# A two-layer decoder on eight cores: score products on row tiles, attention values in halves, other load queues and another order of weight roundings and rests

## The chip, the cores and the metric

One Trainium2 chip, eight cores; each core works on one batch row, with no exchange between them. The metric is the device time of the slowest core in microseconds. Times are called us throughout.

## The reference

The input x has 8 batch rows of 100 tokens with 256 channels; a context has 361 tokens with 192 channels. Each batch row passes six blocks, each with a layer norm in front and its result added to x:

```
x = x + L0_attn(norm(x))            # 16 heads of 16, no mask
x = x + L0_xattn(norm(x), ctx, mask)
x = x + L0_ffn(norm(x))             # 16 experts of 64, 4 chosen by group, and a shared one of 512
x = x + L1_attn(norm(x))            # causal, with biases
x = x + L1_xattn(norm(x), ctx)      # one head of 256
x = x + L1_ffn(norm(x))             # 8 experts of 704, 2 chosen
```

Everything is float32. Both feed-forwards compute all experts for all tokens and weight them; their products need the full precision.

## The kernel before, in words

One program per core, five instruction streams written out by hand (SP, POOL, ACT, DVE, PE), joined by semaphores. There is no planner: what a stream does next is what stands next in it, and a wait holds up everything behind it on its engine.

*Self attention* (`self_attention(s)`, s = 0 and 1). PE makes four projections (`turned_product`, L1019: keys and queries for heads 0 to 7, then for 8 to 15), banks 0 to 3. The queries go to SBUF by ACT (`qT`). A score product has the queries of 8 heads (128 rows) as one operand; so that a head sees only its own 16 rows, the keys are staged once per head, multiplied with a head mask (`kst`, 128 x 16 x 100). DVE stages heads 0 to 7 (L706, L708), POOL heads 8 to 15 from a copy `k1` (L357). Then come, for groups g of four heads: one score product of 400 columns (L1051; in the second attention with a mask product of the same width ahead of it, L1050), maximum and subtraction on DVE (L715, L717), the exponential on ACT (L478), four transposes on PE (L1059), a copy on ACT (L482), and four value products (L1066), all into bank 7. After all four groups DVE takes the reciprocal of the sums (L739), multiplies (L742) and, in the first, adds to x (L746). In the second, two transposes (L1312), a copy on ACT (L631) and the output projection (L1318) follow. Between the groups PE does work for later (the context keys of the cross attention, L1103) or multiplies zeros (`keep_warm`, L1004).

*Layer norm n* (L657 to L681): statistics on DVE, the inverse deviation on POOL (`inverse_deviation(n)`, L346), normed x on DVE, two transposes on PE (L1009), copies on ACT (L447) and DVE (L681).

*Cross attention 0*: float32 values are split in a rounded part and a rest, both in the fast fp32r format, and the products are made of the parts. POOL stages the split queries for heads 4 to 15 (L396). The key parts are stacked by eight transfers on SP's queue (L305). 16 heads run through scores (L1148, L1149), DVE (L784), ACT (L527, L534), transposes (L1165), value products on column tiles (L1185) and four output projections (L1193).

*Feed-forward f*: its weights come in chunks (3 of 1536 KB for f = 0, 16 of some 1 MB for f = 1) into regions of SBUF; the first four chunks of f = 1 start when x has passed the cross attention, later ones when a region is free (`load_chunk`, L294). Each chunk is cut in pieces (6 or 3). For each piece ACT writes the rounded part (`round_weights`, L457), or POOL does for the pieces in `BY_POOL` (L369), and POOL writes the rest (`rests`, L371), or DVE does for those of `by_dve` (L687). `own` is the list of pieces whose rests are POOL's. PE makes three products for each pair of parts (L1227 to L1229). ACT's order is written as a sequence of `round_weights(f, n)`, each for the next n pieces, between its other work; it waits for the chunk's arrival. POOL's order is a sequence of `rests`. DVE makes the last turned rest of the first feed-forward, `turned_rest(2)` (L946), behind a weight rest of `DVE_STAGE2`.

*Cross attention 1* (L1295 to L1342): the products of the query weights with the context keys (`query_keys`, L1295) and with the query bias (`rowX`, L1301, L1324) don't need x and are placed around the second self attention.

*Loads at the start*: SP issues x, ctx, wkv0, wq0, wo0, mask and the first chunk; ACT issues wqkv0, ident, hmask and causal.

## Time and profile before

| | us |
|---|---|
| median of 3 runs | 156.94 (156.67 to 157.07) |
| the profiled execution | 155.69 |
| its span on core 6, the slowest | 153.9 |
| spans of cores 0 to 7 | 153.5, 152.1, 153.8, 151.0, 153.3, 152.1, 153.9, 151.0 |
| second layer norm's start, core 6 | 23.80 |
| x after the cross attention, start of the addition | 46.86 |
| x after the first feed-forward | 67.81 |
| x after the second self attention | 84.90 |
| x after the second cross attention | 93.85 |
| last addition to x | 151.21 |

The profile is of one execution, on the core that took longest; the five lower times are starts of DVE instructions there. Engines are PE (matmuls), PEld (its weight loads, beside the matmuls), DVE, ACT, POOL and SP. A row of a timeline or a wait is one instruction or several of a line run together; L and a number is the line of the kernel. "Granted clock" is the share of PE's full clock. Ends of matmuls are modelled.

### The profile page before, as it was taken

Reading aid. Unit: us, or ns where it says so; the run is one execution under the profiler, and the core shown is the slowest. Engines: PE = TensorE matmul, PEld = TensorE weight load, DVE = VectorE, ACT = ScalarE, POOL = GpSimd, SP = SyncE. Lnnn points to the kernel's source line nnn. Section 1 sums busy time; section 2 is a strip of 40 time slices with the busy share of each in tenths; the row PEclk is TensorE's granted clock in tenths of the full one; section 3 lists DMA queues with packets and bytes.
Section 4 is the critical chain, followed back from the end, with each engine's and each line's share of the span. In section 5 each row is a group of like instructions: output and inputs, shape, how many; then the busy total and the mean of one; then the engine's idle time right before and its main releaser. Section 6 shows DMA issues by size and latency. Waiting matters only on the chain.

```text
span 153.9 us, 2714 instructions; the slowest of 8 cores (151.0 to 153.9 us)
## 1 busy us (share of the span) xinstructions
PE 138.3 (90%) x934; PEld 110.7 (72%) x938; DVE 85.4 (55%) x231; ACT 94.6 (61%) x204; POOL 106.1 (69%) x100
## 2 busy tenths in 40 slices
PE   6199999999997998989999878999999699989992
PEld 2086685856864676856685544799999599979992
DVE  0425728699864646996751625534434489735231
ACT  2112676599997598967866572453554999754230
POOL 1306126699849999809999572999087699999800
PEclk9956999999999999999999999999999999999999
DMA  4896725999951999989300000004699999800000
GB/s 97 234 269 201 299 77 139 318 260 295 313 179 32 332 328 355 353 299 403 156 4 0 0 0 0 4 0 122 227 357 305 322 312 317 298 0 0 0 4 27
DMA packets 6429, 27.84 MB, mean 181 GB/s; under 512 B 1692, under 2 KB 3024, under 8 KB 4496
## 3 DMA queue, kind: packets, MB, share of 16 engines
q1 hardware_dynamic: 5874, 26.77, 52.4%
q10 hardware_dynamic: 542, 0.90, 2.4%
q8 instruction: 8, 0.13, 0.3%
q14 instruction: 5, 0.04, 0.1%
HBM read 26.82 MB, written 0.10 MB: 175 GB/s over the span
## 4 chain that ended last, share of the span: by engine, by line
PE 59%; DMA 21%; DVE 9%; issue 4%; ACT 3%; POOL 0%; ACTq 0%; SPq 0%; DVEq 0%
DMA w_raw<-ffn_in 17%; PE ps L1227 8%; PE ps L1228 7%; PE ps L1229 7%; DMA ident<-ident_in 4%; PE ps L1051 4%; PE ps L1019 4%; PE ps L1066 3%; PE ps L1165 3%; PE ps L1059 2%; PE ps L1004 2%; PE ps L1185 2%; PE ps L1295 2%; PE ps L1009 2%; PE ps L1257 2%
## 5 line engine op out<-in xcount | busy, mean ns | idle before, releaser
L371 POOL TENSOR_TENSOR w_rest<-w_raw,w_rounded 128x512 fp32r<-128x512 f32 (+2 forms) x55 | 88.5, 1641 | 13.5 <-ACT w_rounded L457 13.3
L457 ACT ACTIVATE w_rounded<-w_raw 128x704 fp32r<-128x704 f32 (+2 forms) x64 | 44.6, 744 | 8.6 <-DMA w_raw<-ffn_in 8.6
L1227 PE MATMUL ps<-w_rounded,xh 128*100 128x352 f32 (+1 forms) x76 | 25.6, 336 | 0.0
L1228 PE MATMUL ps<-w_rest,xh 128*100 128x352 f32 (+1 forms) x76 | 25.4, 334 | 0.0
L1229 PE MATMUL ps<-w_rounded,xl 128*100 128x352 f32 (+1 forms) x76 | 25.3, 333 | 0.0
L1227 PE MATMUL ps<-w_rounded,hiddenTh 128*100 128x256 f32 x56 | 17.0, 303 | 3.1 <-DVE hiddenTl L946 3.1
L936 DVE SCALAR_TENSOR_TENSOR hidden<-sg,comb,ps 100x352 f32<-100x352 f32 x16 | 9.3, 578 | 15.0 <-PE ps L1229 9.8
L1228 PE MATMUL ps<-w_rest,hiddenTh 128*100 128x256 f32 x56 | 15.8, 281 | 0.0
L1229 PE MATMUL ps<-w_rounded,hiddenTl 128*100 128x256 f32 x56 | 15.6, 279 | 0.0
L687 DVE TENSOR_TENSOR w_rest<-w_raw,w_rounded 128x704 fp32r<-128x704 f32 (+1 forms) x11 | 14.3, 1309 | 0.0
L346 POOL TENSOR_TENSOR rstd<-veps,mhalf 100x1 f32<-100x1 f32 x6 | 3.3, 554 | 15.7 <-DVE veps L661 15.7
L946 DVE TENSOR_TENSOR hiddenTl<-ps,hiddenTh 128x300 fp32r<-128x300 f32 (+2 forms) x19 | 8.8, 462 | 9.5 <-ACT hiddenTh L562 9.2
L1229 PEld LDWEIGHTS ps<-w_rounded,xl 128*100 128x100 f32 x76 | 12.5, 164 | 0.8
L1228 PEld LDWEIGHTS ps<-w_rest,xh 128*100 128x100 f32 x76 | 12.5, 165 | 0.7
L1227 PEld LDWEIGHTS ps<-w_rounded,xh 128*100 128x100 f32 x76 | 12.5, 164 | 0.7
L553 ACT ACTIVATE sg<-ps 100x352 f32<-100x352 f32 (+1 forms) x17 | 8.0, 468 | 7.9 <-PE ps L1229 7.9
L1227 PEld LDWEIGHTS ps<-w_rounded,hiddenTh 128*100 128x100 f32 x56 | 9.2, 164 | 4.0 <-DVE hiddenTl L946 3.9
L562 ACT ACTIVATE hiddenTh<-ps 128x300 fp32r<-128x300 f32 (+2 forms) x19 | 7.8, 409 | 5.3 <-PE ps L1257 5.3
L1004 PE MATMUL ps<-idle 128*128 128x512 bf16 x29 | 9.7, 451 | 1.3 <-DVE idle L753 1.2
L527 ACT ACTIVATE pX<-pX,mx 100x361 f32<-100x361 f32 x16 | 9.5, 598 | 0.5 <-DVE mx L784 0.5
L1228 PEld LDWEIGHTS ps<-w_rest,hiddenTh 128*100 128x100 f32 x56 | 9.3, 166 | 0.0
L1229 PEld LDWEIGHTS ps<-w_rounded,hiddenTl 128*100 128x100 f32 x56 | 9.2, 165 | 0.0
(182 smaller groups left out, 260.4 us busy)
## 6 DMA issues: line engine op xcount, KB each, us to landing
w_raw<-ffn_in SPq DMA_DIRECT2D x12, 1088.0 KB, 8.0
w_raw<-ffn_in SPq DMA_DIRECT2D x3, 1536.0 KB, 9.4
w_raw<-ffn_in SPq DMA_DIRECT2D x4, 960.0 KB, 6.9
wqkv<-wqkv_in ACTq DMA_DIRECT2D x1, 768.0 KB, 6.4
wqkv<-wqkv_in SPq DMA_DIRECT2D x1, 768.0 KB
wq<-wq_in SPq DMA_DIRECT2D x1, 512.0 KB
wo<-wo_in SPq DMA_DIRECT2D x1, 512.0 KB
wkv<-wkv_in SPq DMA_DIRECT2D x1, 384.0 KB, 9.3
```

Of the source, the lines that this page charges most:

```text
L371: pool.tensor_tensor(rest[f][s][:, cols], raw[f][s][:, cols], rounded[f][s][:, cols].bitcast(F32), ALU.subtract).then_inc(weights[f].rest_ ...
L457: act.activation(rounded[f][s][:, cols], raw[f][s][:, cols], ACT.Copy).then_inc(weights[f].rounded, 1)
L527: act.activation(pX[:, h % RING, 0:S], pX[:, h % RING, 0:S], ACT.Exp, scale=-1.0, bias=mx[:, h:h + 1], accum_out=sm[:, h:h + 1]).then_inc( ...
L553: act.activation(gate if f == 0 and c > 0 else sg[c % len(sg)][:, 0:F.W], gate, ACT.Silu).then_inc(q.silu, 1)
L562: act.activation(hiddenTh[c % 2][:, 0:n, :], ps[:, turned_bank(f, c), 0:n * T], ACT.Copy).then_inc(q.hT, 1)
L687: dve.tensor_tensor(rest[1][s][:, cols], raw[1][s][:, cols], rounded[1][s][:, cols].bitcast(F32), ALU.subtract) \
L936: dve.scalar_tensor_tensor(h, sg[c % len(sg)][:, 0:F.W], comb[:, e:e + 1], up, ALU.mult, ALU.mult) \
L946: dve.tensor_tensor(hiddenTl[c % 2][:, 0:n, :], ps[:, turned_bank(f, c), 0:n * T].rearrange("p (b t) -> p b t", b=n), hiddenTh[c % 2][:, 0 ...
L1004: pe.matmul(ps[:, bank, :], idle[:, 0:128], idle[:], start=True, stop=True)
L1227: pe.matmul(out, lh, rh, start=start, stop=False)
L1228: pe.matmul(out, lh, rl, start=False, stop=False)
L1229: return pe.matmul(out, ll, rh, start=False, stop=stop)
```

## The change

What it does, edit by edit:

1. Keys are staged by `parity` (128 x 2: even or odd head) as `kst` [128, 2, 2, 100], two instructions of 200 columns on DVE and none on POOL. A score product takes 32 rows (two heads) and 200 columns; four of them, on rows 0, 32, 64 and 96, into banks 0 to 3, replace two products over 128 rows. Three projections come before the first scores. Projections are in banks 4 to 7.
2. The value products of heads 0 to 7 and 8 to 15 go to two banks; reciprocal, multiplication, addition (first), transpose, copy and projection (second) run by halves.
3. The four mask products of the second attention are made once, ahead of layer norm 3, and the scores are added to them.
4. SP issues x, wqkv0, waits for x, then wq0, wo0, mask, causal and the first chunk; ACT issues ident, hmask, and behind its first table ctx and wkv0. Ten warming matmuls at the start instead of eight.
5. POOL: the second inverse deviation, the mask and the causal copies come ahead of its first weight rest; six pieces are rounded by POOL instead of two; two rests more stand behind the query staging, and one fewer ahead of the third inverse deviation. DVE's three weight rests of the first feed-forward go to POOL. ACT's roundings follow.
6. Cross attention 0: the first two output projections come one head later in PE's order, `x0_turned_reciprocal(2)` one head sooner in DVE's.
7. The row product (L1301) with its copy moves from ahead of layer norm 3 to behind the second self attention's projection, and the product with `ones` (L1324) behind `query_keys(1)` and a value product, so that all stand ahead of layer norm 4's transposes.

The core of the diff:

```diff
-        BY_POOL = [(1, 0), (1, 1)]
+        BY_POOL = [(0, 3), (0, 4), (0, 5), (1, 0), (1, 1), (1, 2)]
-        DVE_STAGE2 = [(2, 0), (2, 1), (2, 2)]
+        PROJECTED = (4, 5, 6, 7)
+        CONTEXT_KEY_BANKS = (4, 0)
+        CONTEXT_VALUE_BANKS = (4, 2, 3)
+        ATTENDED = (7, 2)
...
@@ sync
             sp.dma_start(x[:], x_in).then_inc(ld.x, 16)
-            sp.dma_start(ctx[:, :, 0:S], ctx_in).then_inc(ld.kv0, 16)
-            sp.dma_start(wkv0[:], wkv0_in).then_inc(ld.kv0, 16)
+            sp.dma_start(wqkv0[:], wqkv0_in).then_inc(ld.w0, 16)
+            sp.wait_ge(ld.x, 16)
             for dst, src in ((wq0, wq0_in), (wo0, wo0_in)):
                 sp.dma_start(dst[:], src).then_inc(ld.x0, 16)
             sp.dma_start(mask[:], mask_in.partition_broadcast(T)).then_inc(ld.x0, 16)
+            sp.dma_start(causal[:], causal_in).then_inc(ld.const, 16)
...
@@ gpsimd
-            stage_keys(0)
+            for marks in (...): pool.memset(marks, MARK).then_inc(pool_made.marks, 1)
+            inverse_deviation(1)
+            pool.wait_ge(ld.x0, 16 * 3)
+            pool.tensor_scalar(mbias[:], mask[:], -1.0, -FMAX, ALU.add, ALU.mult).then_inc(x0.mbias, 1)
...
             rests(0, own[0][:1])
-            inverse_deviation(1)
-            rests(0, own[0][1:3])
...
-            rests(0, own[0][3:9])
+            rests(0, own[0][1:9])
...
-            rests(0, own[0][9:11])
+            rests(0, own[0][9:10])
             inverse_deviation(2)
-            rests(0, own[0][11:])
+            rests(0, own[0][10:])
             rests(1, own[1][:4])
             inverse_deviation(3)
             rests(1, own[1][4:6])
-            stage_keys(1)
...
-            rests(1, own[1][12:14])
+            rests(1, own[1][12:15])
             inverse_deviation(5)
-            rests(1, own[1][14:])
+            rests(1, own[1][15:])
@@ scalar
-            act.dma_start(wqkv0[:], wqkv0_in).then_inc(ld.w0, 16)
             act.dma_start(ident[:], ident_in).then_inc(ld.ident, 16)
             act.dma_start(hmask[:], hmask_in).then_inc(ld.hmask, 16)
-            act.dma_start(causal[:], causal_in).then_inc(ld.const, 16)
...
             table(ACT.Exp)
+            act.dma_start(ctx[:, :, 0:S], ctx_in).then_inc(ld.kv0, 16)
+            act.dma_start(wkv0[:], wkv0_in).then_inc(ld.kv0, 16)
...
             self_attention(0, lambda: rounded_keys(0))
-            round_weights(0, 4)
...
             context_values(1)
-            round_weights(0, 1)
+            round_weights(0, 2)
...
             turned_x(3)
-            x1_query_keys(1)
             round_weights(1, 2)
             act.wait_ge(scaled.biases, 1)
-            self_attention(1)
+            self_attention(1)
+            for k in range(KD):
+                act.wait_ge(att[1].aT_mm, k + 1)
+                act.activation(attnT[:, k, :], ps[:, 5, T * k:T * k + T], ACT.Copy).then_inc(att[1].aT_evac, 1)
             round_weights(1, 1)
-            act.activation(attnT[:], ps[:, 5, 0:KD * T], ACT.Copy).then_inc(att[1].aT_evac, 1)
+            x1_query_keys(1)
             round_weights(1, 3)
@@ vector
-                for g in range(GROUPS // 2): stage_keys(g)
+                for m in range(KD): stage_keys(m)
...
+                for half in range(2):
+                    dve.wait_ge(a.pv_mm, 2 * half + 2)
+                    dve.reciprocal(rinv[:, heads], o[:, :, HD]).then_inc(a.rec, 1)
...
-                    for c, j in DVE_STAGE2[:1]:
-                        weight_rest(c, j)
                     turned_rest(2)
-                    for c, j in DVE_STAGE2[1:]:
-                        weight_rest(c, j)
@@ tensor
+                def scores(m, pair):
+                    pe.wait_ge(a.staged, m + 1)
+                    pe.wait_ge(a.q_evac, m + 1)
+                    if m == 1:
+                        pe.wait_ge(a.sub, pair + 1)
+                    for i in (2 * pair, 2 * pair + 1):
+                        rows = slice(32 * i, 32 * i + 32)
+                        pe.matmul(ps[0:T, i, 2 * T * m:2 * T * m + 2 * T], qT[rows, m, :], kst[rows, m].rearrange("p two t -> p (two t)"),
+                                  start=s == 0, stop=True, skip_group_check=True).then_inc(a.s_mm, 1)
...
+                for u in range(3):
+                    projection(u)
+                scores(0, 0)
+                scores(0, 1)
+                projection(3)
...
+                scores(1, 0)
                 turn(0)
+                scores(1, 1)
+                pe.wait_ge(a.v_evac, 1)
                 fill[0]()
-                pe.wait_ge(a.v_evac, 1)
                 for g in range(1, GROUPS):
                     turn(g)
                     values(g - 1)
                     fill[g]()
+                if s == 1:
+                    turn_attended(0)
                 values(GROUPS - 1)
+                if s == 1:
+                    project_attended(0)
+                    keep_warm(1, 1)
+                    turn_attended(1)
+                    keep_warm(2, 1)
+                    project_attended(1).then_inc(a.wo_mm, 1)
...
+            pe.wait_ge(x0.kl, 1)
             x0_context_values(0)
...
-                if h in (H - 3, H - 2):
-                    x0_project(h - (H - 3))
+                if h == H - 2: x0_project(0)
+            x0_project(1)
             x0_values(GROUPS - 1)
...
+            pe.wait_ge(pool_made.causal, 2)
+            for bank in range(BANKS):
+                pe.matmul(ps[0:T, bank, 0:HG * T], identR[:], causalR[:].rearrange("p h t -> p (h t)"), start=True, stop=True)
-            query_keys(0, 2)
+            query_keys(0, 4)
+            layer_norm(3)
+            keep_warm_split(5)
+            turned_x(3)
+            self_attention(1, [lambda: keep_warm(2, 7), lambda: keep_warm(2, 4), lambda: keep_warm(2, 4), lambda: keep_warm(1, 4)])
             for k in range(KD):
                 last = pe.matmul(ps[0:1, 3, 0:S], bqkx[:, 0, k:k + 1], kX[:, k, :], start=k == 0, stop=k == KD - 1)
-            layer_norm(3)
-            self_attention(1, [lambda: None, lambda: keep_warm(1, 1), lambda: keep_warm(1, 1), lambda: keep_warm(1, 1)])
+            query_keys(1, 0)
+            context_values(1, 4, wkvx).then_inc(x1.v_mm, 1)
             pe.wait_ge(x1.m_evac, 2)
             pe.matmul(ps[0:T, 3, 0:S], ones[:], rowX[:], start=True, stop=False)
-            query_keys(1, 0)
-            context_values(1, 4, wkvx).then_inc(x1.v_mm, 1)
             layer_norm(4)
```

## Rows read from the trace of the kernel before

**Rows 1.** The page: busy time by engine; GB/s moved in 40 equal slices
```profile
PE 138.3 (90%) x934; PEld 110.7 (72%) x938; DVE 85.4 (55%) x231; ACT 94.6 (61%) x204; POOL 106.1 (69%) x100
...
GB/s 97 234 269 201 299 77 139 318 260 295 313 179 32 332 328 355 353 299 403 156 4 0 0 0 0 4 0 122 227 357 305 322 312 317 298 0 0 0 4 27
```

**Rows 2.** The chain that ended last, core 6: start us, us, what
```profile
15.51 0.67 PE ps L1051 x2
...
21.91 0.65 PE ps L1066 x8
22.59 0.27 DVE rinv L739
...
47.70 10.63 DMA w_raw<-ffn_in
...
63.40 2.11 issue
...
68.98 1.31 PE ps L1301 x4
...
84.79 0.78 PE ps L1324 x2
...
86.98 0.86 PE ps L1029 x4
```

**Rows 3.** Timeline, core 6, start to first softmax: start, us, engine, line, [idle before <-releaser]
```profile
5.36 0.43 DVE L657 BATCH_NORM_STATS2 stats<-x 100x6 f32<-100x256 f32 x1 [4.23 <-DMA x<-x_in]
...
7.56 0.60 PE L1009 MATMUL ps<-ident,xn 100*128 100x100 f32 x2 [3.15 <-DMA ident<-ident_in]
...
8.80 3.58 PE L1019 MATMUL ps<-xnT,wqkv 128*128 128x100 f32 x16
...
10.90 1.06 DVE L706 TENSOR_TENSOR kst<-ps,hmask 128x400 f32<-128x400 f32 x2 [2.45 <-DMA hmask<-hmask_in]
...
13.74 0.57 DVE L715 TENSOR_REDUCE mx<-ps 100x4 f32<-100x400 f32 x1 [1.79 <-PE ps L1051]
```

**Rows 4.** Timeline, core 7, the same places
```profile
7.56 2.00 PE L1019 MATMUL ps<-xnT,wqkv 128*128 128x100 f32 x16
...
10.27 0.57 DVE L715 TENSOR_REDUCE mx<-ps 100x4 f32<-100x400 f32 x1 [0.72 <-PE ps L1051]
```

**Rows 5.** Core 6 from 8 to 12 us: busy us of PE, PEld, DVE, ACT, POOL, clock, DMA, GB/s
```profile
8.00:12.00 4.00, 4.00 (x19) 3.58 (x17) 1.32 (x3) 0.76 (x3) 0.04 (x1) 0.50 0.95 285
```

**Rows 6.** DMA issues of the first 20 us: KB each, us to landing
```profile
w_raw<-ffn_in SPq DMA_DIRECT2D x1, 1536.0 KB, 16.5
wqkv<-wqkv_in ACTq DMA_DIRECT2D x1, 768.0 KB, 6.4
...
wkv<-wkv_in SPq DMA_DIRECT2D x1, 384.0 KB, 9.3
```

**Rows 7.** The chain, cross attention, value products
```profile
37.73 0.65 PE ps L1185 x24
```

**Rows 8.** The chain, cross attention, a late projection
```profile
43.43 0.46 PE ps L1193 x2
```

**Rows 9.** Timeline of POOL, 34 to 39 us and 49 to 66 us
```profile
34.06 3.77 POOL L371 TENSOR_TENSOR w_rest<-w_raw,w_rounded 128x512 fp32r<-128x512 f32 x3
37.78 0.61 POOL L369 CAST w_rounded<-w_raw 128x512 fp32r<-128x512 f32 x1
...
49.31 0.56 POOL L346 TENSOR_TENSOR rstd<-veps,mhalf 100x1 f32<-100x1 f32 x1
49.84 15.00 POOL L371 TENSOR_TENSOR w_rest<-w_raw,w_rounded 128x512 fp32r<-128x512 f32 x11
```

**Rows 10.** Waits of ACT, 52 to 60 us: us in total, times, longest
```profile
ACT w_rounded L457 <- DMA w_raw<-ffn_in: 1.9, 2, 1.1
```

**Rows 11.** Core 7 from 62 to 68 us, columns as in rows 5
```profile
62.00:68.00 6.00, 5.63 (x20) 3.10 (x20) 4.32 (x11) 1.77 (x3) 2.17 (x3) 0.72 0.98 338
```

**Rows 12.** Timeline of POOL, late chunks of the second feed-forward
```profile
121.50 24.05 POOL L371 TENSOR_TENSOR w_rest<-w_raw,w_rounded 128x704 fp32r<-128x704 f32 x12 [1.43 <-ACT w_rounded L457]
```

168 lines of the change are left out of this document (74 added, 94 removed).

## The prediction

> **What bounds the kernel now.** I read the page first. TensorE (PE) is busy 90% of the span, POOL 69%, ACT 61%, DVE 55% [rows 1]; no share of that kind says what a change in one stage is worth, so the chain of waits in order of time came next [rows 2]. The reader is to see three things in it. From the first projection to 22.57 it is TensorE from end to end: the first self attention waits for nobody, its matmuls are the path, and DVE's three steps follow. Ahead of that it is a transfer, the identity, for which TensorE waits 3.15 us [rows 3]. In the first feed-forward stage it is a chunk of expert weights (10.63 us), then DVE, with 2.11 us in which nothing is shown. And from 84.79 to 87.84 it is TensorE again, with matmuls that have nothing to do with the next layer norm but stand in front of its transposes.
>
> Then the start by instruction [rows 3]: the layer norm starts at 5.36, when x lands; the projections run from 8.80 and take 3.58 us; DVE waits 2.45 us for the head mask; the first softmax starts at 13.74. Core 7 of the same execution takes 2.00 us for the same projections and has its first softmax 2.71 us behind their start, where core 6 needs 4.94 [rows 4]. The granted clock tells why: half of full speed, the lower level of 1.2 GHz, in core 6 from 8 to 12 us [rows 5]. TensorE of core 6 was idle between 4.4 and 7.56, behind the warming matmuls. The time is that of the slowest core, so the cores with a late and cold start count, and core 6 is one of them. Last, the transfers of the first 20 us: wqkv 6.4 us to landing, wkv 9.3, the first chunk 16.5 [rows 6].
>
> **The change, part by part** (us; minus is faster; core 6 throughout).
>
> *Start.* x shares its queue with wqkv0 alone, the identity and the mask go first on the other, and wq0, wo0 and the chunks behind them wait for x. By 6.0 us some 0.88 MB had moved (97 GB/s for 3.85 us and 234 for 2.15 [rows 1]); x, wqkv0, identity and mask are 0.94 MB, so wqkv0 lands by about 6.4, or 7.1 if it takes its 6.4 us as before. The 0.37 MB of the first 3.85 us hold x, identity and mask (0.17 MB) twice over, where nothing but wqkv0 moves beside them; I take 3.9 us for x's landing instead of 5.36. From there to the first projection the row needs 3.44 us (5.36 to 8.80), so 7.2 us: -1.6. Bounds: 0 (wqkv0 lands at 8.8) and -2.5 (x a microsecond sooner yet, wqkv0 by 6.3). The two more warming matmuls end at 5.5, before the transposes.
>
> *Clock.* The gap in which TensorE idles shrinks from 3.1 us to about 0.3. Between the two cores the cold clock and the mask make 2.2 us up to the first softmax [rows 4]. I take half of it, -1.2, since some core of the eight will still be cold for a part; bounds 0 and -2.5.
>
> *First self attention.* One 400-column score product costs 0.67 us in two instructions (15.51), four make 2.68. Each becomes two products of 200 columns on different rows of the array; alone these cost the same 0.67, overlapped 0.33. That tiles of the array do overlap shows in the cross attention: 24 instructions of 100 columns on column tiles in 0.65 us [rows 7], where 16 of 100 columns on the whole array take 2.00 [rows 4], so 24 would take 3.0. So -1.34, as TensorE is the path. Around these column tiles 0.08 us of issue is shown; with three blocks of row tiles per attention, two switches each, I give back 0.4. The values in two halves shorten what comes behind the last value matmul: 0.27 + 0.43 + 0.43 [rows 2] on 256 columns become some 0.2 + 0.25 + 0.25 on 128; -0.45. Together -1.4. What is late next is the softmax on DVE, 8 passes of 0.57 and V, 5.0 us: it starts some 2 us behind the projections and leaves the last values 1.8 to 2.5 us later, close to TensorE's own end.
>
> *Context loads.* ctx and wkv0 are now issued behind ACT's table load, about 2.2 us later. If they keep their 9.3 us, wkv0 lands at 13.4, and TensorE stands in order before the context keys at about 12: +1.4, bound; with wqkv0 no longer beside them 0. I take +0.3. The waits of these products for V's copy and for the key rests are met.
>
> *Cross attention.* Its two late projections move one place back, the second between values(2) and values(3), where TensorE is the path; before, they stood in front of transposes: 0.46 for the one [rows 8], less a little, +0.35. ACT's one more rounding before the loop costs below 0.1, covered by its wait for DVE of 0.46.
>
> *Layer norm 2 and first feed-forward.* POOL comes late with the deviation already: asked for at 48.16, begun at 49.31 [rows 9]. It now rounds six pieces itself (0.61 each more) and moved two rests behind the query staging. From the staging's end at 34.06: two rests of 1.26, six pairs of 1.92, 1.15 for the router, one rest of 1.25, so 50.5 against 48.5 needed: layer norm 2 comes 0.9 later than before, relative to x. That is mostly covered: ACT waits there 1.9 us in two pieces for weight chunks [rows 10], and those start with x, not with the norm. DVE loses its three weight rests; the first stood in front of the last turned rest for 2.11 us [rows 2], and TensorE behind it for 1.1. -1.1 for that, +0.6 for TensorE's later start through the gates: -0.5. Bounds -1.7 and +0.4. On cores like 7, where the clock is at its lower level for a part of 62 to 68 us, 0.72 in the mean [rows 11], it is worth 1.7 more, but they are not the slowest. POOL reaches layer norm 3 at 67.9, needed 68.9: it is in time by 1.0.
>
> *Second self attention.* Before layer norm 3 the row product (1.31) goes, mask products (4 of 0.2) come: -0.15, as TensorE was only that late. The attention is TensorE's path again, from 71.14 to 82.05: four mask products (0.76) and half the scores (1.34) leave, 0.85 of warming matmuls and 0.4 of switches come: -0.85. The halved tail (transposes, copy, projection of the first half in advance) takes some 2.4 instead of the 3.2 us from 82.09 to 85.32: -0.8. Then the bill: the row product of 1.31 now stands behind the projection, in front of layer norm 4's transposes, where the chain has TensorE already (0.78 + 1.41 + 0.86 while the normed x is ready at 87.17, 0.5 earlier). All of it lies on the path: +1.25. ACT's order (rowX, three roundings, mX) ends at the same time. Together -0.55.
>
> *The rest.* Second feed-forward: POOL has three rests more and the two staging products less, is idle for 3.84 us before the late chunks, and late loads hang on down products as before: 0.
>
> Sum: -1.6 - 1.2 - 1.4 + 0.3 + 0.35 - 0.5 - 0.55 = -4.6. The profiled execution took 155.69 (span 153.9, 1.8 around it), so 151.1; the median of the runs is 1.25 above that execution: 152.3.
>
> **The rivals.**
> - *More than that* (0.15): the clock is full before the projections in all cores, x lands near 3, and no switch costs anything: 1.3 + 0.5 + 0.4 more, 150.1. For it: core 7's start. [...]
> - *Late loads take the front's gain* (0.12): the same 4.1 MB move in the first 21 us whatever the order; wkv0 at 13.4 stops TensorE for 1.4, the first chunk (landed at 21.2 [rows 6]) stops ACT's rounding before the queries, 0.9 more: 154.3.
> - *The row tiles don't overlap* (0.10), so that this part does not do what it says: 1.34 back in each attention, 155.0.
> - *POOL becomes the bound, slower than before* (0.08). From the staging to layer norm 3 it has 17 rests of 1.26, six copies with 0.66, four wide rests of 1.65: 32.0 us with 1.0 to spare. Late in the kernel, beside DVE and ACT, 12 rests of 704 columns take 24.05 us, 2.00 each [rows 12]: 1.21 times as long as those. At that rate it is 6.7 - 1.0 = 5.7 late at layer norm 3, and the kernel comes to 158.0. It decides where the pieces run 17% slower, (4.6 + 1.0) / 32. Against: in 49.84 to 64.84, as crowded, the eleven pieces keep that pace [rows 9].
> - *Gains and costs cancel* (0.03).
>
> **How the numbers follow.** The forecast as summed has 0.52. 152.3 is its value; the range 149.6 to 155.2 takes in the two rivals above it, and below it the half of what start, clock, switches and feed-forward could give more. The measurement can tell 0.3%, 0.47 us. Faster: 0.52 + 0.15 + 0.12 + 0.10 = 0.89; the same 0.03; slower 0.08.
>
> **What would show it.** In the profile after: layer norm 0 at 3.9, projections at 7.2; the second layer norm's start near 19 instead of 23.80; score pairs whose starts lie 0.1 apart, not 0.17; no wait of TensorE for ctx; DVE's wait for the deviation in layer norm 2 about 2 us; the last down product of the first feed-forward without a wait; from the second attention's last projection to the transposes 4.3 us instead of 3.0. A projection start after 8.5, or a wait of DVE for POOL at layer norm 3, would make the prediction wrong.

## The result, and the profile after

| | us |
|---|---|
| median after | 164.46 (164.43 to 165.34, 4 executions) |
| median before, same chip | 156.81 (156.08 to 157.07, 4 executions) |
| ratio | 1.052, 95% interval 1.045 to 1.060: slower |
| forecast | 152.3 (149.6 to 155.2) |
| profiled execution after | 164.43, span 162.3 on core 4 |

The time is not spread over the kernel, and not over the cores. This is the table of cores of the profiled execution (span, mean granted clock), the first rows to read:

```profile
core 0: 148.3 us, clock 1.000
core 1: 155.8 us, clock 0.967
...
core 4: 162.3 us, clock 0.916
core 5: 162.0 us, clock 0.916
```

Core 0 runs the same program 14 us faster than core 4, and faster than any core of the profiled execution before (151.0 to 153.9). Six executions after were listed; in each of them one to three cores, not always the same ones, have 160.8 to 163.6 us at a mean clock of 0.906 to 0.926, and the others 147.0 to 156.3. Of 592 core spans of the kernel before that were taken beside the experiments below, one is over 158. A kernel's time is that of its slowest core, so one such core is the whole loss.

TensorE of cores 4 and 0, timeline from the first transposes, columns as in [rows 3]:

```profile
5.43 0.54 PE L1005 MATMUL ps<-ident,xn 100*128 100x100 f32 x2
5.77 1.03 PE L995 MATMUL ps<-idle 128*128 128x512 bf16 x2
9.07 1.96 PE L1015 MATMUL ps<-xnT,wqkv 128*128 128x100 f32 x12 [2.27 <-DMA wqkv<-wqkv_in]
10.96 1.00 PE L1046 MATMUL ps<-kst,qT 32*100 32x200 f32 x8
```
```profile
5.43 0.38 PE L1005 MATMUL ps<-ident,xn 100*128 100x100 f32 x2
5.65 0.60 PE L995 MATMUL ps<-idle 128*128 128x512 bf16 x2
7.45 1.55 PE L1015 MATMUL ps<-xnT,wqkv 128*128 128x100 f32 x12 [1.20 <-DMA wqkv<-wqkv_in]
8.99 0.72 PE L1046 MATMUL ps<-kst,qT 32*100 32x200 f32 x8
```

Three things are to be seen. The transposes are 2.1 us sooner than in [rows 3]: x landed at 3.0 to 3.6 on all cores. Then TensorE waits for wqkv0, on all eight cores, 0.77 to 2.88 us; the projections start at 7.04 to 9.63. And the same two warming matmuls take 1.03 us on core 4 and 0.60 on core 0, so core 4 is at the lower level, 1.2 GHz, there. What follows on core 4 (busy us of PE, PEld, DVE, ACT, POOL, granted clock, DMA share, GB/s):

```profile
10.00:12.00 2.00, 2.00 (x15) 1.31 (x14) 0.57 (x2) 0.25 (x1) 0.00 (x0) 0.51 1.01 313
...
16.00:20.00 4.00, 4.00 (x19) 2.58 (x17) 2.07 (x4) 1.29 (x3) 0.00 (x0) 0.50 0.62 255
20.00:24.00 4.00, 4.00 (x19) 3.34 (x21) 0.54 (x1) 1.56 (x4) 0.00 (x0) 0.50 0.12 47
...
34.00:36.00 2.00, 2.00 (x16) 1.63 (x16) 0.62 (x2) 1.50 (x5) 0.85 (x1) 1.00 0.52 123
```

TensorE is busy without a gap and stays at 0.50 through the whole first self attention and beyond it, to 33.9 us. The longest stretch of that kind before, at the start, was core 6's, from 7.3 to 14.1 us ([rows 5] shows 8 to 12 of it). A core that stays at the lower clock through an attention is called trapped below. Layer norm 1 starts at 28.91 on core 4, at 19.19 on core 0. Core 5 is the same; cores 1, 2, 3 and 6 were at the lower level too, but rose at 12.9 to 16.5.

The stages between, from start to start of the layer norms, on cores at the full clock:

| stage | before | after |
|---|---|---|
| projections of the first attention to layer norm 1 | 12.49 (core 7) | 11.74 (cores 0 and 7) |
| layer norm 1 to 2 | 23.5 | 24.45 |
| layer norm 2 to 3 | 20.8 to 21.0 | 19.15 to 19.2 |
| layer norm 3 to 4 | 17.09 | 16.6 |
| layer norm 4 to 5 | 9.02 | 10.48 |
| layer norm 5 to the end of the last addition | 56.2 to 57.4 | 55.8 to 57.6 |

Core 7 after, recorded at 1.00 too, took 26.41 from layer norm 1 to 2, and is left out of that row. Cores 1 to 5, which drop to 0.50 behind layer norm 2 (between 50 and 66 us), need 20.7 for layer norm 2 to 3; before, three cores did so at 62 to 70 us and lost 1.1 in the next stage.

Layer norm 2 waits for POOL, as forecast: on core 2 DVE's wait is 1.39 us, and POOL comes from a rest to the deviation without a pause (compare [rows 9]):

```profile
48.40 1.27 POOL L366 TENSOR_TENSOR w_rest<-w_raw,w_rounded 128x512 fp32r<-128x512 f32 x1
49.63 0.57 POOL L350 TENSOR_TENSOR rstd<-veps,mhalf 100x1 f32<-100x1 f32 x1
...
50.23 0.61 DVE L656 TENSOR_SCALAR xn<-ps,rstd 100x128 f32<-100x128 f32 x2 [1.39 <-POOL rstd L350]
```

And behind the second self attention the row product (L1328) stands in TensorE's order, core 0 (in [rows 2] it stood ahead of layer norm 3, L1301):

```profile
78.79 1.38 PE L1328 MATMUL ps<-kX,bqkx 128*1 128x361 f32 x4
80.10 1.48 PE L1316 MATMUL ps<-kX,wqxT 128*128 128x361 f32 x4
81.42 1.03 PE L1025 MATMUL ps<-wkvx,ctx 96*128 96x256 f32 x4
82.38 0.85 PE L1334 MATMUL ps<-rowX,ones 1*100 1x361 f32 x2
83.15 0.39 PE L1005 MATMUL ps<-ident,xn 100*128 100x100 f32 x2
```

### The profile page after: what moved, and what is told of

Read it like the earlier page. It is cut to its first block, busy times and chain, and to the rows that moved or that the text cites. A ratio compares the mean times of both kernels' runs of the same rounds, so it can differ in the third digit from the quotient of the medians.

```text
span 162.3 us, 2768 instructions; the slowest of 8 cores (148.3 to 162.3 us)
## 1 busy us (share of the span) xinstructions
PE 149.2 (92%) x960; PEld 117.9 (73%) x964; DVE 84.4 (52%) x234; ACT 92.4 (57%) x199; POOL 110.5 (68%) x103
## 4 chain that ended last, share of the span: by engine, by line
PE 65%; POOL 13%; DMA 9%; DVE 6%; issue 3%; ACT 2%; SPq 0%; DVEq 0%; ACTq 0%
PE ps L1244 11%; PE ps L1245 11%; PE ps L1246 11%; POOL w_rest L366 7%; DMA wqkv<-wqkv_in 5%; DMA w_raw<-ffn_in 5%; PE ps L1062 5%; PE ps L1118 3%; PE ps L1025 3%; PE ps L1015 3%; PE ps L1274 3%; PE ps L1054 3%; POOL w_rounded L364 2%; PE ps L1046 2%; PE ps L995 2%
## 5 line engine op out<-in xcount | busy, mean ns | idle before, releaser
L366 POOL TENSOR_TENSOR w_rest<-w_raw,w_rounded 128x704 fp32r<-128x704 f32 (+2 forms) x58 | 93.9, 1651 | 6.5 <-ACT w_rounded L448 6.0
L448 ACT ACTIVATE w_rounded<-w_raw 128x704 fp32r<-128x704 f32 (+2 forms) x60 | 42.4, 751 | 6.6 <-DMA w_raw<-ffn_in 6.6
L1244 PE MATMUL ps<-w_rounded,xh 128*100 128x352 f32 (+1 forms) x76 | 26.2, 345 | 0.0
L1245 PE MATMUL ps<-w_rest,xh 128*100 128x352 f32 (+1 forms) x76 | 26.1, 344 | 0.0
L1246 PE MATMUL ps<-w_rounded,xl 128*100 128x352 f32 (+1 forms) x76 | 26.0, 342 | 0.0
L1245 PE MATMUL ps<-w_rest,hiddenTh 128*100 128x256 f32 x56 | 15.7, 281 | 0.0
L1246 PE MATMUL ps<-w_rounded,hiddenTl 128*100 128x256 f32 x56 | 15.7, 281 | 0.0
L1246 PEld LDWEIGHTS ps<-w_rounded,xl 128*100 128x100 f32 x76 | 12.9, 170 | 1.0
L1244 PEld LDWEIGHTS ps<-w_rounded,xh 128*100 128x100 f32 x76 | 12.9, 169 | 0.9
L995 PE MATMUL ps<-idle 128*128 128x512 bf16 x31 | 11.3, 482 | 1.4 <-DVE idle L743 1.2
L672 DVE TENSOR_TENSOR w_rest<-w_raw,w_rounded 128x704 fp32r<-128x704 f32 x8 | 11.4, 1426 | 0.0
```

What stands on the lines that cost most here:

```text
L366: pool.tensor_tensor(rest[f][s][:, cols], raw[f][s][:, cols], rounded[f][s][:, cols].bitcast(F32), ALU.subtract).then_inc(weights[f].rest_ ...
L448: act.activation(rounded[f][s][:, cols], raw[f][s][:, cols], ACT.Copy).then_inc(weights[f].rounded, 1)
L672: dve.tensor_tensor(rest[1][s][:, cols], raw[1][s][:, cols], rounded[1][s][:, cols].bitcast(F32), ALU.subtract) \
L995: pe.matmul(ps[:, bank, :], idle[:, 0:128], idle[:], start=True, stop=True)
L1244: pe.matmul(out, lh, rh, start=start, stop=False)
L1245: pe.matmul(out, lh, rl, start=False, stop=False)
```

## The experiments

Sixteen kernels, in four groups; each group shared a chip and the runs of the kernel before. "Core mean" is the mean span over all cores of all executions listed (of before beside it), which tells small gains apart where the slowest core hides them, but compares only within a group or by its difference to before; "over 158" counts spans of single cores.

| kernel | median us (range) | ratio to before, 95% | core mean, before | over 158 |
|---|---|---|---|---|
| e1_warm_gap | 156.78 (155.46 to 162.61) | 0.998 (0.993 to 1.003) | 152.0, 153.1 | 1 of 80 |
| e2_full_rows | 157.67 (156.89 to 158.55) | 1.006 (1.003 to 1.010) | 153.0, 153.1 | 0 of 80 |
| e3_before_new_loads | 157.14 (156.32 to 158.72) | 1.002 (0.998 to 1.005) | 153.0, 153.1 | 0 of 88 |
| e4_after_old_loads | 165.92 (164.62 to 166.72) | 1.054 (1.046 to 1.062) | 155.5, 153.1 | 14 of 40 |
| e5_row_as_fill | 155.31 (154.5 to 164.43) | 0.986 (0.981 to 0.992) | 150.8, 153.5 | 1 of 32 |
| e6_projections_back | 156.52 (155.62 to 157.59) | 0.996 (0.992 to 0.999) | 152.6, 153.5 | 0 of 88 |
| e7_no_fills | 155.95 (155.23 to 156.55) | 0.990 (0.986 to 0.994) | 151.8, 153.5 | 0 of 64 |
| e8_three_together | 155.19 (154.13 to 159.22) | 0.985 (0.977 to 0.993) | 150.6, 153.5 | 0 of 32 |
| e9_three_and_pool | 159.00 (151.63 to 172.63) | none | 150.6, 153.0 | 3 of 48 |
| e10_pool_early | 158.76 (155.73 to 161.67) | none | 151.9, 153.0 | 2 of 32 |
| e11_full_rows_first | 156.47 (155.73 to 157.59) | 1.001 (0.996 to 1.006) | 152.3, 153.0 | 0 of 80 |
| e12_e9_dense_first | 159.39 (153.73 to 159.99) | none | 150.1, 153.0 | 0 of 32 |
| e13_before_rests | 154.72 (153.25 to 155.29) | 0.983 (0.975 to 0.990) | 151.0, 153.0 | 0 of 32 |
| e14_best_rows | 153.96 (153.79 to 156.61) | 0.979 (0.971 to 0.987) | 150.2, 153.0 | 0 of 32 |
| e15_dense_only | 156.33 (155.53 to 172.28) | 0.998 (0.994 to 1.001) | 152.7, 153.0 | 4 of 80 |
| e16_before_rests_loads | 155.54 (155.22 to 159.55) | 0.992 (0.988 to 0.995) | 150.8, 153.0 | 0 of 80 |

### What holds a core at the lower clock: e1 to e4, e11, e15

**e1_warm_gap**

```diff
             layer_norm(0)
-            keep_warm(2, 0)
+            keep_warm(10, 0)
```

> The changed kernel with ten warming matmuls instead of two between the first layer norm's transposes and the first projection. Theory A (TensorE's idle wait of 0.8 to 2.9 us for wqkv0 is what sends the clock to its lower level, and that is the loss): hardly any core falls before the projections, no core stays at the lower level to 33 us, slowest span 151 to 153, time about 153 to 155 (0.98 of the kernel before). Theory B (a core, once at the lower level, is kept there by the score products on row tiles): fewer cores fall, but one that does still ends near 161; time 155 to 164, depending on the execution. Theory C (where wqkv0 lands has nothing to do with it): as the changed kernel, 164.

156.78: 7.7 us gone with eight matmuls on zeros. In the profiled execution all cores started the projections at the full clock and no core was at the lower level before 48 us. One core in 80 was over 158 (160.5, in the execution of 162.61). So the loss is the clock, and the idle stretch ahead of the projections is what mostly brings it about. Closing that gap makes the trap rare, it doesn't abolish it: of the 296 core spans of e1 and of e5 to e8 below, which all have the ten matmuls, three were over 157. One of them was profiled, core 2 of e8 (157.1): it had no wait ahead of its projections, went down at 16.5 us, inside the attention, and stayed at 0.50 to 26.4.

**e2_full_rows**

```diff
-  ... qT[rows, m, :], kst[rows, m].rearrange(...)
+  ... qT[:, m, :], kst[:, m].rearrange(...)
```

> The changed kernel with each score product over all 128 rows of the array instead of 32 (same 16 instructions of 200 columns per attention; the sums then mix the heads, so the attention's values are not the reference's). Costs 0.09 us more per instruction where the row tiles overlap: 16 x 0.09 = 1.4 per attention, 2.8 in all. Theory B: the clock rises again within the first self attention as in the kernel before (by about 16 us), no span over 157, time 156 to 158. Theory A: the cores at the lower level stay, time 164 to 167.

157.67, no core in 80 over 156.4. The gap is still there, and cores still fall, but they rise again within the score products. Core 1, TensorE, and the clock in the same stretch:

```profile
8.68 2.63 PE L1015 MATMUL ps<-xnT,wqkv 128*128 128x100 f32 x12 [2.18 <-DMA wqkv<-wqkv_in]
11.11 2.13 PE L1046 MATMUL ps<-kst,qT 128*100 128x200 f32 x8
13.07 0.58 PE L1015 MATMUL ps<-xnT,wqkv 128*128 128x100 f32 x4
```
```profile
10.00:12.00 2.00, 2.00 (x10) 1.91 (x9) 0.45 (x2) 0.25 (x1) 0.00 (x0) 0.50 1.04 317
12.00:14.00 2.00, 2.00 (x13) 1.85 (x13) 1.37 (x3) 0.31 (x2) 0.00 (x0) 0.92 0.77 223
```

The kernel's values are wrong with it, as the sums mix the heads, but the instructions are the same. The edit changes the rows that a score product takes, and with them the time of the block: the first eight take 1.40 us from start to start on core 0, at the full clock, where they took 0.66. So theory B, as stated, stands: behind a fall, products on 32 rows don't bring the clock back, the same products on 128 rows do. Of the 2.8 us that the full rows were expected to cost, the two attentions show 0.64 and 0.72.

**e3_before_new_loads**: the kernel before with change 4 alone.

```diff
             sp.dma_start(x[:], x_in).then_inc(ld.x, 16)
-            sp.dma_start(ctx[:, :, 0:S], ctx_in).then_inc(ld.kv0, 16)
-            sp.dma_start(wkv0[:], wkv0_in).then_inc(ld.kv0, 16)
+            sp.dma_start(wqkv0[:], wqkv0_in).then_inc(ld.w0, 16)
+            sp.wait_ge(ld.x, 16)
...
-            act.dma_start(wqkv0[:], wqkv0_in).then_inc(ld.w0, 16)
...
+            act.dma_start(ctx[:, :, 0:S], ctx_in).then_inc(ld.kv0, 16)
+            act.dma_start(wkv0[:], wkv0_in).then_inc(ld.kv0, 16)
...
-            keep_warm(8, 0)
+            keep_warm(10, 0)
```

> The kernel before with the new load queues and order alone (SP: x, wqkv0, wait for x; ACT: ident, hmask, ctx and wkv0 behind its table) and the two warming matmuls more. Theory A: wqkv0 lands at 7 to 9.5, TensorE waits 1 to 3 us for it at the same place, and a core stays at the lower level to 33 us: time 162 to 166. Theory B: the clock falls on some cores before the projections but rises by 16 us, as the score products are of 400 columns on all rows: time 155 to 158.

157.14, the same as before. The load order alone neither gains nor traps. TensorE waits 0.38 to 3.05 us for wqkv0 here too and the projections start at 7.11 to 9.54, as in the changed kernel; six cores fell between 8 and 12 us, and all rose by 16. x's earlier landing comes to nothing, since wqkv0 lands later.

**e4_after_old_loads**: the changed kernel with the loads of before, that is e3's diff the other way round; only the ten warming matmuls at the start stay.

> The changed kernel with the loads of the kernel before (SP: x, ctx, wkv0 first and no wait for x; ACT: wqkv0, ident, hmask, causal). Theory A (load order): layer norm 0 back at 5, the time falls to 154 to 156. Theory B (row tiles): the idle stretch ahead of the transposes is back, some core falls and stays at the lower level through the first self attention: time 162 to 165.

165.92, 14 cores of 40 over 158. That settles theory A: the queue of wqkv0 is not the cause. An idle stretch of either kind ahead of the projections will do, the wait for wqkv0 or the one for the identity, and the kernel before had the second [rows 3].

**e11_full_rows_first**

```diff
+  operands = (qT[:, m, :], kst[:, m]) if s == 0 else (qT[rows, m, :], kst[rows, m])
```

> The changed kernel (two warming matmuls before the projections as in it), with score products over all 128 rows in the first self attention alone; the second keeps its row tiles (the first attention's values are then not the reference's). If it is the row tiles of the first attention that keep a core at the lower clock: no core over 158, time 155.5 to 157, and 0.7 less than e2_full_rows. If row tiles in the second attention matter as well, or something else: cores over 158 stay, 160 to 165.

156.47, no core over 156. Layer norm 3 to 4 is 16.62 again where e2 has 17.34 (both on cores at the full clock): row tiles in the second attention are worth 0.72 us and don't trap there, in this kernel.

**e15_dense_only**

```diff
                 scores(0, 1)
+                if s == 0:
+                    keep_warm(3, 7)
                 projection(3)
```

> The changed kernel with three warming matmuls of 512 columns inside the first self attention, behind its first score products, and nothing else. If it is dense work that was missing behind the fall: a core that falls rises again by 16 to 20 us, no core over 158, time 155.5 to 157.5. If it takes more than that (or the place matters): cores over 158 in some runs, time 160 to 165.

In nine of ten executions no core was over 154.9; in the tenth all four cores of one die took 158.1 to 170.2 at clocks down to 0.79, which is another thing than the trap (one to three cores, 0.91) and which I can't explain. One execution of e9 is of that kind (172.63, two cores at 160.7 and 170.5 with 0.814 and 0.776). In the profiled execution seven cores fell and all rose by 16 us. So three dense matmuls behind the first score products lift a core that fell, where the eight ahead of the projections keep it from falling; the ratio to before is 0.998 in both, and the three cost 0.56 us at the full clock (12.20 in e12 and 11.65 in e9 from the projections to layer norm 1).

### Where the rest of the forecast went: e5 to e8

All on top of e1. **e5_row_as_fill**

```diff
-  [lambda: keep_warm(2, 7), lambda: keep_warm(2, 4), lambda: keep_warm(2, 4), lambda: keep_warm(1, 4)]
+  [lambda: keep_warm(2, 7), lambda: row_product(0), lambda: row_product(1), lambda: keep_warm(1, 5)]
```

> As e1_warm_gap (changed kernel, ten warming matmuls ahead of the projections), with the row product's two halves in place of two pairs of warming matmuls in the second self attention, and gone from in front of layer norm 4's transposes. If the row product is the cost of that stage as the trace says: layer norm 4 to layer norm 5 falls from 10.48 to 9.1 to 9.2 us; layer norm 3 to 4 grows by 0 to 0.5 (each half 0.69 in place of 0.43); 0.9 to 1.3 less than e1_warm_gap in all. If something else was late there: 10.48 stays.

Layer norm 4 to 5: 8.97 on all eight cores; layer norm 3 to 4: 17.4 (16.6 in e1). A group takes 1.82 us where it took 1.43, and there are two, so the attention gives back 0.8 of the 1.5. Core mean 1.2 less than e1, and some 1.5 less by its difference to before. One core of 32 was at 162.3 with a clock of 0.916, as the trapped cores of the changed kernel.

**e6_projections_back**

```diff
-                if h == H - 2:
-                    x0_project(0)
                 if h % HG == 3 and h > HG:
                     x0_values(h // HG - 1)
-            x0_project(1)
+                if h in (H - 3, H - 2):
+                    x0_project(h - (H - 3))
```

and `x0_turned_reciprocal` at `h % HG == 2` throughout.

> As e1_warm_gap, with the first cross attention's projections and reciprocal in the order of the kernel before. If the new order costs what the trace shows (0.6 for a projection between two value blocks and 0.35 for a late wide reciprocal): layer norm 1 to 2 falls from 24.43 to 23.5 on every core, and as POOL is then 0.9 later for layer norm 2 relative to it, between 0 and 0.9 of that is left at the end. If POOL's six rounded pieces are what made the cross attention longer: 24.4 stays.

Layer norm 1 to 2 is 23.7 on six of eight cores: 0.75 of the 0.95 is this edit's, so POOL's six pieces are not the cause. But layer norm 2 to 3 grew on five cores to 21.4 to 23.1, with the clock at 0.50 between 48 and 56 us: TensorE waits longer for POOL's deviation (1.80 us on core 4, 1.23 on core 1 of e1), and falls. Core mean 0.5 more than e1, though the two groups ran on different chips (before: 153.5 and 153.1).

**e7_no_fills**

```diff
-            keep_warm_split(5)
+            keep_warm(1, 5)
...
-  [lambda: keep_warm(2, 7), lambda: keep_warm(2, 4), lambda: keep_warm(2, 4), lambda: keep_warm(1, 4)]
+  [lambda: None] * 4
```

> As e1_warm_gap, with none of the seven warming matmuls between the groups of the second self attention and one in place of the eight narrow ones ahead of it. If these stand on TensorE's path: layer norm 3 to 4 falls from 16.6 to 15.2 to 15.6 us at the full clock. If they are what keeps the clock: the clock is at its lower level between 70 and 80 us on some cores and the stage takes 17 or more there.

Both halves of the expectation came true. On cores 2 and 5 layer norm 3 to 4 is 15.2. The other six fall to the lower level between 74 and 84 us: three of them take 16.4 to 16.6, three 17.3 to 17.7, and these three need 11.0 to 11.4 for layer norm 4 to 5. Core 0:

```profile
72.00:76.00 4.00, 3.84 (x33) 2.67 (x32) 3.86 (x8) 3.33 (x7) 4.00 (x3) 1.00 0.57 235
76.00:80.00 4.00, 4.00 (x31) 3.84 (x31) 0.77 (x4) 1.69 (x4) 4.00 (x4) 0.67 0.00 0
80.00:84.00 4.00, 3.78 (x9) 1.43 (x9) 1.10 (x4) 0.77 (x2) 1.70 (x2) 0.50 0.00 0
```

So the fills cost 1.4 us (16.6 against 15.2), and they are the price of row tiles there: what I had counted as saved on the score products is spent on them.

**e8_three_together**: e6's diff, and

```diff
+  [lambda: None, lambda: row_product(0), lambda: row_product(1), lambda: None]
...
+            keep_warm(1, 5)
```

> The three together on top of e1_warm_gap (row product as two fills, the other fills gone, projections back): if the costs are separate, layer norm 1 to 2 at 23.5, 3 to 4 at 15.7 to 16.0, 4 to 5 at 9.1, together 2.2 to 3.2 less than e1_warm_gap, so 153.5 to 154.6, which is 0.98 to 0.985 of the kernel before. If POOL decides layer norm 2, 0.9 of it is not there: 154.5 to 155.5.

155.19. The stages are 23.7, 16.6 and 8.97; the middle one was expected at 15.7 to 16.0. Layer norm 2 to 3 is 21.4 to 22.9 on six cores: POOL again. The profiled execution was the slowest of the four, 159.22, by core 2's fall inside the first attention that e1 tells of.

### POOL, and what a trap can look like later: e9, e10, e12

**e10_pool_early** (on e1) and **e9_three_and_pool** (on e8):

```diff
-            rests(0, own[0][1:9])
+            rests(0, own[0][1:8])
...
-            rests(0, own[0][9:10])
             inverse_deviation(2)
-            rests(0, own[0][10:])
+            rests(0, own[0][8:])
```

> As e8_three_together, with one of POOL's rounded pieces and two of its rests moved from ahead of layer norm 2's deviation to behind it (3.2 us of POOL). If POOL's lateness is what took the 0.75 of the projections back: layer norm 2 waits no more for POOL, layer norm 2 to 3 falls from 20.0 to 22.8 to about 19 to 20 on every core, no core falls to the lower clock at 48 to 56 us, and the time is 1 to 2.5 less than e8: 153 to 154.5. If the rests then come too late for the down products or for layer norm 3: layer norm 2 to 3 stays above 20.

> As e1_warm_gap with that POOL edit alone: layer norm 1 to 2 unchanged at 24.4 (if POOL's rounded pieces are not its cause), layer norm 2 to 3 shorter by 0.5 to 1.2; time 155 to 156.3.

The stage did what was expected: layer norm 2 to 3 is 19.26 to 19.35 on all eight cores of both, and none was at the lower level there; layer norm 1 to 2 stays at 24.4 in e10. The time did not. In one execution of e9 all cores took 147.9 to 149.5, 151.63 us in all, the fastest execution of this study; in the other five at least one was at 155.9 or more. Core 3 of the profiled one shows why:

```profile
66.00:68.00 2.00, 1.82 (x14) 1.48 (x14) 0.69 (x2) 1.82 (x4) 2.00 (x2) 1.00 1.03 392
68.00:72.00 4.00, 3.92 (x18) 2.43 (x17) 2.63 (x5) 1.60 (x5) 4.00 (x4) 0.50 0.72 246
...
84.00:88.00 4.00, 4.00 (x15) 2.78 (x15) 0.50 (x2) 1.47 (x5) 0.00 (x0) 0.50 0.00 0
```

It is the trap of the first attention in the second, 20 us at 0.50 with TensorE busy. That e8 took the warming matmuls out there can't be the whole reason. e7 and e8 lack them too, and no core profiled in them stays down through the second attention. e10 has them all and still two cores in 32 at 159.0 and 159.5, with 0.936 as mean clock, where the trapped cores of e9 have 0.933 to 0.935; no trace shows those two. What e9, e10 and e12 share is the POOL edit, and it had a cost of its own: POOL is now late for layer norm 3. DVE waits 0.71 to 0.78 us for that deviation on every core of their profiled executions, TensorE's idle stretch ahead of the transposes is 1.04 to 1.11 us where e8 has 0.47 at most, and layer norm 3 to 4 takes 17.2 us on cores that don't fall, instead of 16.6. Core 4 of e8, then core 3 of e9, which goes down at 68 us:

```profile
65.45 0.57 PE L1003 MATMUL ps<-ident,xn 100*128 100x100 f32 x2 [0.47 <-DVE xn L656]
```
```profile
65.26 0.61 DVE L655 TENSOR_SCALAR xn<-ps,rstd 100x128 f32<-100x128 f32 x2 [0.74 <-POOL rstd L350]
65.67 0.57 PE L1002 MATMUL ps<-ident,xn 100*128 100x100 f32 x2 [1.07 <-DVE xn L655]
```

That this longer stretch is what sets off the second trap is argued, not shown: no run closed it alone.

**e12_e9_dense_first**: e9 with e15's diff.

> As e9_three_and_pool, with three warming matmuls (512 columns, full array) in the first self attention behind its first score products. If full-array work is what brings the clock up there: no core over 157 in any run and fewer cores at the lower clock between 10 and 30 us than e9; cost on a core at the full clock 0.65 at most. Time 153 to 155, less spread between executions than e9.

159.39: the first attention is clean on all cores, the second traps core 6 from 70 to 90 us. Its core mean, 150.1, is the lowest of the study for all that. The expectation of "no core over 157" fell; it named the wrong attention.

### What can be had: e13, e14, e16

**e13_before_rests**: the kernel before, and nothing but

```diff
-        DVE_STAGE2 = [(2, 0), (2, 1), (2, 2)]
+        DVE_STAGE2 = []
...
-            rests(0, own[0][3:9])
+            rests(0, own[0][3:8])
...
-            rests(0, own[0][9:11])
             inverse_deviation(2)
-            rests(0, own[0][11:])
+            rests(0, own[0][8:])
```

and the same shift by one behind layer norm 4.

> The kernel before, with DVE's three weight rests of the first feed-forward given to POOL and POOL's third deviation ahead of three more rests. If these two explain the stage: POOL no longer late for layer norm 2 (1.15 us before), layer norm 2 to 3 falls from 20.9 to 21.5 to 19.3 to 19.8; no trap, as the score products are the old ones; time 154.5 to 155.5, which is 0.985 to 0.99 of the kernel before. If DVE's rests were covered: 156 to 157.

154.72, 0.983, of four executions. Layer norm 2 to 3 is 18.6 to 19.7 on all cores (20.8 to 21.5 before). The two moves, DVE's rests to POOL and POOL's deviation ahead of three rests, were not told apart; together they are worth 2.5 us by the medians and 2.0 by the core means, and they have nothing to do with row tiles.

**e14_best_rows**: the changed kernel with the diffs of e1, e15, e6, e9 and e5, and

```diff
-            keep_warm_split(5)
+            keep_warm(5, 5)
```

> The changed kernel with ten warming matmuls ahead of the first projections, three inside the first self attention, the cross attention's projections back, POOL's three pieces behind layer norm 2, the row product as two fills, and five warming matmuls of 512 columns in place of the eight narrow ones ahead of the second self attention. If dense full-array work keeps row tiles from the trap: no core over 157, spans 148 to 150, time 151.5 to 153. If row tiles can trap a core all the same: one core at 157 to 160 in a part of the executions, time 159.

153.96, 0.979, of four executions, faster than both kernels. From e13, which has no row tiles, it is not told apart: the ranges overlap (153.25 to 155.29, and 153.79 to 156.61). All cores of the profiled execution are at clocks of 0.996 to 1.000:

```profile
PEclk9999999999999999999999999999999999999998
```

Spans are 148.5 to 151.8, not the 148 to 150 expected: layer norm 3 to 4 is 18.2, of which 17.4 is e5's, guards and row product, and most of the rest POOL's lateness for layer norm 3 as in e9 (DVE waits 0.73 to 0.77 us).

**e16_before_rests_loads**: e13 with the diffs of e3 and e1.

> e13_before_rests with the new load order and ten warming matmuls ahead of the first projections, old score products. If the start's gain is there once the clock is kept: layer norm 1 starts near 20.5 to 21.5 on most cores (22.4 before), and the time is 0.5 to 1.5 less than e13: 153.5 to 155. If the late wqkv0 takes it: as e13.

Layer norm 1 at 20.5 to 22.0, as expected, and the four cores that stay up take 147.5 to 149.5 in all. But in the profiled execution the other four fall to 0.50 between 24 and 34 us, around the queries of the cross attention, and take 28.0 to 29.4 from layer norm 1 to 2 instead of 23.5. They fall in or behind an idle stretch: on core 3 ACT waits 4.68 us for the first chunk, POOL 4.30 for ACT's rounded part, and the second deviation, which in this kernel stands behind that rest, comes at 25.40, so that TensorE is idle for 4.10 us. The change has that deviation ahead of the rest; here the order is the old one. Core 4 of e13, with the old loads, waits 3.21 us for that chunk and falls too, so the new order of loads is at most what makes it more frequent. A chunk that comes late was one of the forecast's rivals, and in this kernel it is what costs. The median is 155.54, 0.8 more than e13.

## Why the prediction was wrong

**The sign.** 152.3 forecast, 164.46 measured. The step that failed is *Clock*: "the gap in which TensorE idles shrinks from 3.1 us to about 0.3", worth -1.2. It fell at two places. First its premise, the landing of wqkv0: I had it at 6.4, or 7.1 if it takes its 6.4 us as before [rows 6]. It took 5.7 to 8.3 us (5.5 to 6.4 on the eight cores before), the projections could begin at 7.04 to 9.63, and the gap was 0.77 to 2.88 on every core. I had let it share the bandwidth with x, the identity and the mask alone, though wq0 and wo0 are issued as soon as x is there, and ctx and wkv0 behind ACT's table; that these are what it waits for is argued, as no run moved them alone. Second and worse, the step looked only at what makes the clock fall, and not at what had brought it back. Core 6 before fell at 7.3 and rose at 14.1, and what TensorE did just up to there is one row of its timeline, score products of 400 columns on 128 rows:

```profile
12.17 2.48 PE L1051 MATMUL ps<-kst,qT 128*100 128x400 f32 x4
```

The change takes them away, and I priced them by their duration alone. e2 and e11 show that products over all rows at that place lift the clock, and that the row tiles there don't; -1.2 was forecast for the clock, and with full rows instead of the tiles the kernel takes 157.67 and 156.47 instead of 164.46. Of the six cases none had a core that stays at half clock through an attention, so the 8% for "slower" was on the wrong mechanism: POOL.

**Start, -1.6.** x landed at 3.0 to 3.6, sooner than 3.9; the projections began at 7.04 to 9.63 instead of 7.2, after 8.5 on five of the eight cores, which the forecast names as a sign of being wrong. e3: the new order is worth 0 (1.002, 0.998 to 1.005).

**First self attention, -1.4.** At the full clock 11.74 against 12.49, so -0.75. The row tiles do overlap: the first eight instructions take 0.66 us from start to start (8.99 to 9.65) and 1.40 on 128 rows in e2. The later blocks, two tiles each, take 0.52 against 0.68. Full rows cost 0.64 in this attention (12.38 in e2). I had halved all alike.

**Context loads, +0.3.** No wait for ctx or wkv0; 0.

**Cross attention, +0.35.** +0.95; e6 gives 0.75 of it to the new order. The mechanism was named, the size was off: a projection between the last two blocks of values is 0.6 on the path. The wide reciprocal, 0.55 to 0.59 instead of 0.23 here, took as long in e6 (0.56 and 0.69 on core 0), so it is no part of those 0.75; the 0.2 that e6 leaves open may be its.

**Layer norm 2 and first feed-forward, -0.5.** POOL was late by 1.4 (2.05 forecast). What DVE's three rests were worth I had at -1.1; the stage is 1.7 shorter at the full clock, and 1.2 to 2.3 in e13, where POOL is in time and the rest is as before. The rival that has POOL as the bound at layer norm 3 was not seen: POOL was idle for 1.07 to 2.75 us ahead of that deviation on every core read, and DVE didn't wait.

**Second self attention, -0.55.** +0.95: -0.5 up to layer norm 4, +1.46 behind it (1.25 forecast, the row product; e5 confirms it by taking it away). Of the forecast -1.8 ahead of it, row tiles gave 0.72 (e2, e11) where 1.34 less 0.4 for switches was forecast, and the fills cost 1.4 (e7) where 0.85 was; I had them as a cost apart from the clock. The 0.5 that is left of the difference no run places.

Without the trap the change would be worth 1.1 us of core mean (e1: 152.0 against 153.1), or 0.1 by the medians (156.78 against 156.88), not 4.6; the stages at the full clock add up to -0.55. So even without the trap the forecast was 3.5 to 4.5 us too low.

## What to carry to other kernels

An instruction that keeps TensorE full is also what keeps or restores its clock. Before replacing dense products by ones on a part of the rows, look in the profile for stretches at 0.50 and ask which instructions stand where they end; if the replaced ones do, put full-array work in their place and pay for it (e15: three matmuls). A wait on another engine counts twice, for itself and for the clock that it can take behind it (e6, e16). And read a time that is the maximum over cores by the table of cores first: one core in eight at half clock through one attention is 5% of the kernel, while the mean over cores still tells what each edit is worth.

## What the runs showed of the hardware that was not expected

- **Busy is not enough for the clock.** In the first self attention of core 4 after, TensorE is busy 4.00 of 4.00 us from 16 to 24 us and stays at 0.50. The Trainium skill, "TensorE: Matmul & The Clock Gate", What's actually happening, says that activity releases the throttle. The trace agrees for work on 128 rows (e2, e15) and not for an attention whose score products take 32. Nor is a core at the full clock safe in such an attention: core 2 of e8 went down inside it. Whether it is the rows themselves or the shorter time of such blocks was not told apart: e2 changes both.
- **Every core starts low.** The ten warming matmuls at the start took 4.45 us on both cores, where ten at the full clock take 2.32 (e1, behind the transposes). Core 4's next ones, at 5.77, still ran at the lower level (1.03 for two); core 0's did not (0.60). The column of the clock says 1.00 for both up to 8 us, so durations have to be read beside it. Core 5 of e4 took 20.60 us from the projections to layer norm 1, as long as that execution's core 0 at 0.50, with 1.00 in the column and 0.99 as its mean.
- **A third level, 0.81.** On the chip of e1 to e4 most cores of these kernels have it for 8 to 18 us in the first feed-forward, here core 2 of e1:

```profile
58.00:62.00 4.00, 4.00 (x34) 4.00 (x33) 1.69 (x3) 3.68 (x7) 4.00 (x4) 0.81 0.78 209
```

  The median of the kernel before was 156.88 on it and 156.67 to 157.47 on the others, so it moves none of the verdicts. The Trainium skill, same page, Seeing it yourself, has a limiter that takes a die to 13/16 of the clock when three of its cores run dense matmuls; 0.81 agrees with that figure.
- **A small copy of DVE beside POOL.** The wide reciprocal (100x128) took 0.58 us on core 1 of e1, in the middle of POOL's casts and rests, and 0.23 on core 0 before, where POOL was idle for 2.82 us:

```profile
40.09 0.58 DVE L787 COPY rwide<-rinv 100x128 f32<-100x128 f32 x1
```
```profile
41.76 0.23 DVE L794 COPY rwide<-rinv 100x128 f32<-100x128 f32 x1
...
42.58 1.27 POOL L371 TENSOR_TENSOR w_rest<-w_raw,w_rounded 128x512 fp32r<-128x512 f32 x1 [2.82 <-ACT w_rounded L457]
```

  The Trainium skill, "SBUF — State Buffer", SBUF: two separate sides, says that DVE, in an instruction of a two-port mode, and POOL share one pair of ports, which the first of them holds for its whole instruction. These rows agree, but other copies beside a busy POOL took 0.24 to 0.31, and no run took POOL away there, so the cause is argued, not shown.
